# Normalised self-attention over 9,216 positions: all matmuls moved to 64x64 array tiles, scores in plain float32, the program unrolled

## What was changed

All matmuls of the main loop use quarters of the array, 64 rows by 64 columns. Scores of a unit are four plain float32 matmuls with 64 rows of contraction: the normalised input `g` is the moving operand as it is (positions of the first half of a chunk on the lower 64 rows, of the second half on the upper 64), and theta is folded into phi's side, so that the stationary `y` is theta-transposed times phi's output; the part of theta's bias there is the same for all n and drops out of the softmax. The second product is cut by rows: the lower 64 positions of a block for one chunk are issued beside the upper 64 for the chunk before, into the other bank. Ten and eleven chunk turns lie between the scores and the two halves of the second product, and `probs` has 12 chunk slots (36 units). The preparation of the next group's `y` and `v` is one block of 8 matmuls in chunk 5, over ring place 0. The split into high and low parts is gone, GpSimd normalises the next group and `g`, the maxima, sums and factors are computed as before, and all turns are unrolled.

```diff
-        probs = sb("probs", [P, UNITS, CHUNK])
-        x_parts = sb("x_parts", [P, N], F32R)
-        y_high = sb("y_high", [P, 2, G, P], F32R)
-        y_low = sb("y_low", [P, 2, G, P], F32R)
+SLOTS = 12
+LOW_LAG = 10
+UP_LAG = LOW_LAG + 1
+ADD_LAG = UP_LAG + 1
+PREPARE = 5
...
+        probs = sb("probs", [P, SLOTS, G, CHUNK])
+        g = sb("g", [P, NCH, HALF])
...
+        def z_place(c):
+            if c < TAIL:
+                return zbank[:, c % 2, :]
+            at = (c - TAIL) % (2 * RING)
+            return ring[:, at // 2, at % 2 * HALF:(at % 2 + 1) * HALF]
+        def turns(turn):
+            for t in range(TG + 1):
+                turn(t)
...
-                for part in (y_high, y_low):
-                    for h in range(2):
-                        n0 = j * CHUNK + h * HALF
-                        last = nc.tensor.matmul(ring[:, place, h * HALF:(h + 1) * HALF],
-                                                part[:, rep % 2, b, :], x_parts[:, n0:n0 + HALF],
-                                                start=(part is y_high), stop=(part is y_low))
+            def scores(t, k):
+                j, b = k // G, k % G
+                if UNITS * t + k >= RING:
+                    pe.wait_ge(probs_made, UNITS * t + k - RING + 1)
+                if b == 0:
+                    if t % GROUPS == 0:
+                        if t == 0 and j == 0:
+                            pe.wait_ge(g0_ready, 1)
+                        else:
+                            pe.wait_ge(g_ready, (NCH if t else 0) + j)
+                    if t == 0 and j == 0:
+                        pe.wait_ge(yv_read, 2)
+                    if j == PREPARE + 1 and t < TG - 1:
+                        pe.wait_ge(yv_read, 2 * t + 4)
+                    if t == SWAP and j == 1:
+                        pe.wait_ge(mean_made, 2)
+                    if t == SWAP and j == 2:
+                        pe.wait_ge(variance_read, 2)
+                for r in range(2):
+                    rows = slice(r * C, (r + 1) * C)
+                    for half in range(2):
+                        last = nc.tensor.matmul(
+                            ring[half * C:(half + 1) * C, b, r * HALF:(r + 1) * HALF],
+                            y[rows, t % 2, b, half * C:(half + 1) * C], g[rows, j, :], start=True, stop=True)
+                last.then_inc(scores_made, 1)
+            def second_product(row, c, b, first, final):
+                group, j = place(c)
+                rows = slice(row * C, (row + 1) * C)
+                for h in range(2):
+                    last = nc.tensor.matmul(
+                        z_place(c)[h * C:(h + 1) * C, :], v_scaled[rows, group % 2, j, b, :],
+                        probs[rows, c % SLOTS, b, h * HALF:(h + 1) * HALF], start=first, stop=final)
+                return last
+            def second_products(t, j, between):
+                low, up = NCH * t + j - LOW_LAG, NCH * t + j - UP_LAG
+                has_low, has_up = 0 <= low <= LAST, up >= 0
+                if has_low:
+                    group, at = place(low)
+                    if at in v_piece_at:
+                        pe.wait_ge(v_made, len(V_PIECES) * group + v_piece_at[at] + 1)
+                    if low >= 2 and t < TG:
+                        pe.wait_ge(added, low - 1)
+                    if t == TG:
+                        n = low - TAIL
+                        if n < 2 * RING:
+                            pe.wait_ge(probs_made, UNITS * TG - RING + n // 2 + 1)
+                        else:
+                            pe.wait_ge(added, low - 2 * RING + 1)
+                for b in range(G):
+                    if has_low:
+                        last = second_product(0, low, b, b == 0, False)
+                    if has_up:
+                        if b == 0:
+                            pe.wait_ge(z_done, NCH * t + j - LOW_LAG)
+                        last = second_product(1, up, b, False, b == G - 1)
+                    if b == 0:
+                        between()
+                last.then_inc(z_done, 1)
+            def make_yv(t):
+                parity = t % 2
+                if t:
+                    pe.wait_ge(group_ready, t)
+                else:
+                    pe.wait_ge(group0_ready, 1)
+                lower, upper = x_group[0:C, parity, :], x_group[C:P, parity, :]
+                for b in range(G):
+                    for half in range(2):
+                        m0 = b * P + half * C
+                        last_v = nc.tensor.matmul(ring[half * C:(half + 1) * C, 0, b * C:(b + 1) * C],
+                                                  lower[:, m0:m0 + C], WX_T[0:C, :], start=True, stop=True)
+                        if b == 0:
+                            last_y = nc.tensor.matmul(ring[half * C:(half + 1) * C, 0, HALF:HALF + GM],
+                                                      A_T[C:P, :], upper, start=True, stop=True)
+                last_y.then_inc(y_full, 1)
+                last_v.then_inc(v_full, 1)
...
+            def turn(t):
+                for j in range(NCH):
+                    if t < TG:
+                        for k in range(G * j, G * j + G):
+                            scores(t, k)
+                    def between():
+                        if j == PREPARE and t < TG - 1 or t == SWAP and j < 2:
+                            pe.wait_ge(probs_made, UNITS * t + G * j + 1)
+                        if j == PREPARE and t < TG - 1:
+                            make_yv(t + 1)
+                        if t == SWAP and j == 0:
+                            pe.wait_ge(half_stat_made, 2)
+                            mean_over_group(half_stat[:, 1, 0:1], 0).then_inc(mean_full, 1)
+                        if t == SWAP and j == 1:
+                            pe.wait_ge(second_made, 2)
+                            mean_over_group(second[:, 1:2], 0).then_inc(variance_full, 1)
+                    if NCH * t + j >= LOW_LAG:
+                        second_products(t, j, between)
...
+                for j in range(NCH):
+                    if NCH * t + j >= SLOTS:
+                        act.wait_ge(z_done, NCH * t + j - SLOTS + UP_LAG - LOW_LAG + 1)
+                    for b in range(G):
+                        k = G * j + b
+                        act.wait_ge(max_taken, UNITS * t + k + 1)
+                        nc.scalar.activation(probs[:, (NCH * t + j) % SLOTS, b, :], ring[:, b, :], ACT.Exp,
+                                             bias=neg_max[:, t % 2, k:k + 1],
+                                             accum_out=chunk_sum[:, t % 2, k:k + 1]).then_inc(probs_made, 1)
+                act.wait_ge(diff_made, t + 1)
+                nc.scalar.activation(correction[:, :], max_diff[:, :], ACT.Exp).then_inc(correction_made, 1)
...
+            def take_yv(t):
+                parity = (t + 1) % 2
+                dve.wait_ge(y_full, t + 2)
+                nc.vector.tensor_scalar(y[:, parity, :, :].rearrange("p b m -> p (b m)"), ring[:, 0, HALF:HALF + GM],
+                                        y_b, None, ALU.add).then_inc(yv_read, 1)
+                dve.wait_ge(v_full, t + 2)
+                if t > 0:
+                    dve.wait_ge(v_made, len(V_PIECES) * t)
+                nc.vector.tensor_tensor(v[:, parity, :, :], ring[:, 0, 0:G * C].rearrange("p (b c) -> p b c", b=G),
+                                        v_bias.unsqueeze(1).to_broadcast([P, G, C]), ALU.add).then_inc(yv_read, 1)
+            def add_z(t, j):
+                c = NCH * t + j - ADD_LAG
+                group, at = place(c)
+                dve.wait_ge(z_done, NCH * t + j - ADD_LAG + 2)
+                if group >= GROUPS:
+                    dve.wait_ge(acc_loaded[at], 32)
+                if group % GROUPS == SWAP:
+                    ins = nc.vector.scalar_tensor_tensor(acc[:, at, :], z_place(c), W_b, acc[:, at, :],
+                                                         ALU.add, ALU.add)
...
+            def turn(t):
                 for j in range(NCH):
+                    if NCH * t + j >= ADD_LAG:
+                        add_z(t, j)
+                    if t == TG:
+                        if j == 0:
+                            join_sums(TG - 1, (TG - 1) % 2)
+                        continue
+                    for k in range(G * j, G * j + G):
+                        take_max(t, k)
+                        if k == 0 and t:
+                            join_sums(t - 1, (t - 1) % 2)
+                    if j == NCH - 1:
+                        join_maxima(t)
+                    if j == PREPARE and t < TG - 1:
+                        take_yv(t)
+                    if t == SWAP - 1:
+                        dve.wait_ge(stage_loaded, 32 * (j + 1))
+                        nc.vector.bn_stats(bn[:, j, :], stage[:, :]).then_inc(bn_taken, 1)
+                        if j == NCH - 1:
+                            aggregate(1)
+                    if t == SWAP and j == 0:
```

(214 more changed lines are left out.)

532 lines of the change are left out of this document (88 added, 444 removed).

## The program it belongs to

```python
# x: (2, 64, 96, 96) float32; theta, phi, W: 64x64 with biases
def _gn(v, G=32, eps=1e-5):        # group norm, 2 channels a group
    g = v.reshape(B_, G, C_ // G, H_, W_)
    m = jnp.mean(g, axis=(2, 3, 4), keepdims=True)
    s = jnp.var(g, axis=(2, 3, 4), keepdims=True)
    return ((g - m) / jnp.sqrt(s + eps)).reshape(v.shape)

def _L0_conv_ref(frame, ...):      # frame = _gn(x), N = 96 * 96 = 9216
    x = conv1x1(frame, theta_w, theta_b).reshape(B, Cc, N).transpose(0, 2, 1)
    y = conv1x1(frame, phi_w, phi_b).reshape(B, Cc, N)
    scores = jnp.einsum('bnc,bcm->bnm', x, y)
    attn = jax.nn.softmax(scores, axis=1)          # over n
    z = jnp.einsum('bnm,bmc->bnc', attn, x)
    return conv1x1(z.transpose(0, 2, 1).reshape(B, Cc, H, Wd), W_w, W_b)

x = x + _L0_conv_ref(_gn(x), ...)
```

## Baseline

| What | Value |
|---|---|
| Median of 3 runs | 2584.35 us |
| Span of the profiled execution | 2583.8 us |
| PE busy (matmul) | 2548.4 us, 99%, 10,692 instructions |
| PEld busy (weight loads) | 1298.5 us, 50% |
| DVE busy (VectorE) | 2086.9 us, 81% |
| ACT busy (ScalarE) | 1493.8 us, 58% |
| Granted TensorE clock | nine tenths or more in all 40 slices |
| Chain that ended last | PE 96%, DVE 2%, ACT 1%; scores (L395) 48%, second product (L411) 45% |
| Row maximum (L660), mean of one | 1216 ns, x1296 |
| Exponential (L536), mean of one | 1111 ns and 199 ns for its sum, x1296 |

### One profiled run, no edit

One profiled execution on the slowest core, in us unless ns is written; L12 is line 12 of the kernel. 1 busy time (PEld: TensorE's weight loads), 2 busy tenths in 40 slices (PEclk: granted clock), 3 DMA queues, 4 the chain that ended last, 5 costly groups with the idle time before them and its releaser, 6 DMA issues.

```text
span 2583.8 us, 34252 instructions
## 1 busy us (share of the span) xinstructions
PE 2548.4 (99%) x10692; PEld 1298.5 (50%) x10692; DVE 2086.9 (81%) x2687; ACT 1493.8 (58%) x2660; POOL 185.0 (7%) x122
## 2 busy tenths in 40 slices
PE   6999999999999999999999999999999999999998
PEld 3555555555555555555545555555555555555553
DVE  6888788888887788888978888887888888877875
ACT  4655555555555555555565555555555555555553
POOL 2100000000000000000130000000000000000000
PEclk9999999999999999999999999999999999999999
DMA  2000000000000000000130000000000000000001
GB/s 53 4 6 3 3 3 3 6 3 3 3 6 3 3 3 6 3 3 11 48 94 10 4 3 3 6 3 3 3 6 3 3 3 5 4 3 3 0 0 37
DMA packets 16301, 24.21 MB, mean 9 GB/s; under 512 B 3136, under 2 KB 9280, under 8 KB 16272
## 3 DMA queue, kind: packets, MB, share of 16 engines
q1 hardware_dynamic: 15504, 22.43, 3.2%
q10 hardware_dynamic: 624, 1.18, 0.2%
q0 software_dynamic: 144, 0.25, 0.0%
HBM read 19.12 MB, written 4.72 MB: 9 GB/s over the span
## 4 chain that ended last, share of the span: by engine, by line
PE 96%; DVE 2%; ACT 1%; issue 0%; DMA 0%; POOL 0%; SPq 0%; ACTq 0%; POOLq 0%
PE ring L395 48%; PE zbank L411 45%; PE zbank L423 1%; DVE neg_max L660 1%; PE zbank L431 1%; PE ring L375 1%; ACT probs L536 0%; DMA acc<-x 0%; DVE x_parts L625 0%; ACT x_whole L501 0%; POOL x_parts L819 0%; DVE bn L709 0%; DVE g_chunk L592 0%; PE zbank L441 0%; DVE y L585 0%
## 5 line engine op out<-in xcount | busy, mean ns | idle before, releaser
L536 ACT ACTIVATE probs<-ring,neg_max 128x1024 f32<-128x1024 f32 x1296 | 1429.9, 1111 | 1029.9 <-PE zbank L411 1004.3
L660 DVE TENSOR_REDUCE neg_max<-ring 128x1 f32<-128x1024 f32 x1296 | 1505.2, 1216 | 112.0 <-PE ring L395 107.6
L411 PE MATMUL zbank<-probs,v_scaled 128*64 128x512 f32 x5184 | 1207.5, 601 | 3.2 <-DVE v_scaled L695 3.2
L395 PE MATMUL ring<-x_parts,y_high 128*128 128x512 f32 x2592 | 866.9, 415 | 7.3 <-ACT probs L536 5.0
L395 PE MATMUL ring<-x_parts,y_low 128*128 128x512 f32 x2592 | 807.8, 393 | 0.0
L411 PEld LDWEIGHTS zbank<-probs,v_scaled 128*64 128x64 f32 x5184 | 334.5, 136 | 656.2 <-issue 635.9
L395 PEld LDWEIGHTS ring<-x_parts,y_high 128*128 128x128 f32 x2592 | 430.9, 188 | 398.2 <-ACT probs L536 342.6
L395 PEld LDWEIGHTS ring<-x_parts,y_low 128*128 128x128 f32 x2592 | 486.6, 188 | 112.5
L655 DVE TENSOR_TENSOR acc<-zbank,acc 128x512 f32<-128x512 f32 x414 | 285.6, 690 | 316.1 <-PE zbank L411 314.6
L837 POOL TENSOR_TENSOR v_scaled<-v,factor 128x384 f32<-128x384 f32 x96 | 139.7, 1476 | 2242.3 <-DVE factor L698 2242.3
L536 ACT ACTIVATION_READ_ACCUMULATOR probs<-ring,neg_max 128x1 f32 x1296 | 257.3, 199 | 0.0
(11 more groups left out here) (64 smaller groups left out, 312.9 us busy)
## 6 DMA issues: line engine op xcount, KB each, us to landing
x_group<-x SPq DMA_DIRECT2D x96, 96.0 KB, 2.4
g_chunk<-x SPq DMA_DIRECT2D x36, 128.0 KB, 2.7
out<-acc SPq DMA_DIRECT2D x36, 128.0 KB, 2.3
acc<-x SPq DMA_DIRECT2D x18, 128.0 KB, 2.7
acc<-x ACTq DMA_DIRECT2D x3, 384.0 KB, 8.3
acc<-x SPq DMA_DIRECT2D x3, 384.0 KB, 10.4
wide_weights_sb<-wide_weights POOLq DMA_DIRECT2D x1, 129.5 KB, 8.0
theta_half<-theta_T POOLq DMA_DIRECT2D x2, 32.0 KB, 8.0
```

The costliest lines, as they stand in the source:

```text
L395: last = nc.tensor.matmul(ring[:, place, h * HALF:(h + 1) * HALF], part[:, rep % 2, b, :], x_parts[:, n0:n0 + HALF], start=(part is y_high ...
L411: last = nc.tensor.matmul(zbank[h * C:(h + 1) * C, z_bank(rep, ("z", j)), :], v_scaled[:, j, b, :], probs[:, G * j + b, h * HALF:(h + 1) * ...
L536: nc.scalar.activation(probs[:, k, :], ring[:, place, :], ACT.Exp, bias=neg_max[:, rep % 2, k:k + 1], accum_out=chunk_sum[:, k:k + 1]).the ...
L660: nc.vector.tensor_reduce(neg_max[:, rep % 2, k:k + 1], ring[:, ring_place(rep, ("s", k)), :], AX.X, ALU.max, negate=True).then_inc(max_ta ...
```

## Measured

Faster: a run takes 9.9% less time than it did.

The kernel after takes 2329.27 us (median of 4 runs, 2329.21 to 2330.18) against 2584.32 us before: ratio 0.9013, 95% interval 0.9000 to 0.9026. It is 255 us faster, inside the stated range and 14 us above the predicted time.

What follows compares the result with a forecast made beforehand. TensorE was taken to bound the kernel: 432 turns of 5.16 us make 2229 us, plus 53 us for y and v, 25 us start and 10 us for the end and batch change: 2317 us. Predicted 2315 us, between 2265 and 2450 us.

Steps and rivals of the forecast that it cites:

- The main cause: Main loop: TensorE bounds the kernel, and its chunk turn falls from 5.76 us to 5.16 us.
- A turn of six times 0.86 us: Chunk turn: with all four quarters side by side, scores and second product take 0.86 us each; three units make 5.16 us.
- The feared case: Quarters in different rows don't overlap: a turn takes 10.3 us, the kernel about 4500 us; slower was given 0.13.
- the scores' fall to the full rate: Scores of a chunk turn: from 3.03 us to about 2.6 us.
- the change of array shape that disappears: Chunk turn: the array's change of shape, twice a turn, goes; no size of its own was given.
- gains almost nothing: Second product, 2.73 us a turn: two column tiles already run side by side at full rate, so almost no gain.
- VectorE was said to keep the pace: Chunk turn: VectorE's work is 4.6 us, so TensorE still bounds, with 0.5 us to spare.
- The start: Start of the kernel: about 25 us in the sum.
- The block for y and v: Preparation of the new y and v: about 1.1 us in each of 48 groups, 53 us.
- 10 us for the second and third together: Last second products and stores, and waits at the change of batch: another 10 us in the sum.

## Looking back

### Why the prediction was right

The main cause stands as predicted: TensorE was the bound, and its time of a chunk turn fell from 5.76 us, or 5.70 us in many turns, to 5.15 us. Fewer columns are not the reason: the second product is six steps of 0.43 us in either form. What went are two changes of the array's shape a turn, 0.15 us each, and float32r's own pace, 0.23 us a turn. The quarters allow it because four of them run side by side without a gap. The Trainium skill, "TensorE: Matmul & The Clock Gate", Part 3, says that small matmuls at different places in rows and columns run concurrently; the trace agrees, with 24 instructions of 0.43 us in 2.57 us.

**A turn of six times 0.86 us.** It was said that a turn takes 5.16 us if all four quarters overlap. It measured 5.15 us in the trace, and the scores fell from 3.03 to 2.57 us where about 2.6 us had been said. The feared case, that quarters in different rows run one after another and the kernel takes some 4500 us, didn't come.

**Where the 255 us came from.** The prediction named the scores' fall to the full rate and the change of array shape that disappears, without a price for each. Two runs give it. With the second product alone put back to 128x64 column tiles the kernel took 2453.84 us: both stretches of the turn were 2.73 us in place of 2.58 us, so a change of shape costs 0.15 us, and two a turn 125 us in all. The Trainium skill, "TensorEngine Tiling (Array Packing)", Key Properties, says that a change of tiling mode drains TensorE; the runs show a cost at each change, 0.15 us, and not whether a drain makes it. With the scores alone put back to float32r on the full array, which also changes shape twice a turn, the kernel took 2534.22 us, 80 us more: that is float32r's own pace, twelve matmuls in 2.80 us where the same columns take 2.57 us in the quarters. By the turns it is more: 0.23 us in each of the 422 turns that have both stretches are 97 us. Between these two runs some 20 us come back elsewhere, since with the scores put back the preparation of y and v takes 0.3 us a group less and TensorE doesn't wait at the change of batch.

The other 50 us up to 2584 us were not divided by a run; the traces give a part. In the kernel before, the time of a group runs from one preparation of y and v to the next:

```profile
1031.21 0.44 PE L423 MATMUL zbank<-g_parts,phi_high 128*128 128x384 f32 x1
...
1083.33 0.44 PE L423 MATMUL zbank<-g_parts,phi_high 128*128 128x384 f32 x1
...
1135.73 0.44 PE L423 MATMUL zbank<-g_parts,phi_high 128*128 128x384 f32 x1
```

That is 52.26 us a group in the mean. With the scores put back it is 51.83 us, with the second product put back 50.12 us, and in the kernel after 47.27 us. So 5.0 us a group, some 240 us in 48 groups, went inside the groups, and 0.43 us of them, some 20 us in all, belong to the 50 us; waits for a ring place (a weight load of the third unit held 0.22 us by ScalarE in the kernel before) are among them. The rest lies outside the steady groups: the first scores start at 23.8 us and not at 31.7 us, and the matmuls that apply theta, 37 us of TensorE's time over both batches' starts, are gone.

**The second product "gains almost nothing".** True of its matmuls, which already ran two at a time at full rate; its stretch still fell from 2.73 to 2.58 us, and that is the shape's 0.15 us.

**The rest of the program.** Unrolling was given no gain, and has none: the kernel before with its loops unrolled took 2595.21 us, 10.7 us more. VectorE was said to keep the pace at 4.6 us of work a turn; it was busy 4.4 us a turn (710 of 850 us from 1400 to 2250 us), and in the steady turns it waits for TensorE.

**The 14 us that were missed.** The forecast was 2315 us, rounded from a sum of 2317 us, whose smaller terms were off in both directions, so that the small miss is in part luck. The start took 23.8 us instead of 25. The block for y and v costs 0.92 us a group and not 1.1 us, 9 us less in all: from one block to the next, nine turns of 5.15 us and this:

```profile
1188.44 0.27 PE L299 MATMUL ring<-made_weights,x_group 64*64 64x64 f32 x1
...
1235.71 0.27 PE L299 MATMUL ring<-made_weights,x_group 64*64 64x64 f32 x1
```

Three terms were too small. First, the turns before the first second product have only scores, and there VectorE and ScalarE set the pace; timeline of PE at the start:

```profile
31.73 3.39 PE L247 MATMUL ring<-g,y 64*64 64x512 f32 x24 [0.55 <-ACT probs L367]
35.40 3.39 PE L247 MATMUL ring<-g,y 64*64 64x512 f32 x24 [0.29 <-ACT probs L367]
39.08 3.39 PE L247 MATMUL ring<-g,y 64*64 64x512 f32 x24 [0.29 <-ACT probs L367]
```

3.67 us a turn is three maxima of 1.218 us, not 2.58 us of scores; from 31.7 to 46.4 us VectorE was busy 14.1 of 14.7 us. The second product starts at 68.5 us, and from the first scores at 23.8 us that is 44.8 us for 11 turns of scores, 16 us above 11 x 2.58 us. Second, the change of batch cost 9 us (below). Third, after the last scores at 2289.8 us there were 38.6 us to the end, where the sum has eleven second products left, 28.4 us (twelve run, since the two halves lie a turn apart). The prediction had 10 us for the second and third together and nothing for the first. With these, 2317 - 1 - 9 + 16 + 9 + 10 - 10 = 2332 us, and 432 turns 0.01 us shorter take 4 us off: 2328 us, the span of the profiled execution.

### What to carry to other kernels

Where matmuls of two forms alternate, look at the steps at the seam: here every change of the array's shape cost 0.15 us, 5% of a stretch of 2.73 us, and one common shape won it back although no column fewer was streamed. Count packed matmuls by steps, one for as many instructions as there are quarters, and check in the timeline that four fall into one step. When TensorE gets faster, sum the stretches without overlap (first turns, change of batch, last products) apart: they have other bounds, and the whole miss lay in them.

### What the runs showed of the hardware that was not expected

Float32r on the full array took 0.233 us a matmul at 512 columns and, in one run with narrower scores, 0.180 us at 384. The columns are 0.053 us for 128, so 0.02 us a matmul at either length don't go with them. It isn't the full array alone: in a run of the kernel before with its second product on the full array too, six plain float32 instructions of 512 columns on 128x128 took 2.57 us, 0.43 us each, as in the quarters. Whether it belongs to float32r or to short instructions stays open.

GpSimd, working in program order, stopped TensorE at the change of batch. GpSimd's timeline:

```profile
1155.68 2.07 POOL L529 TENSOR_SCALAR g<-stage,mean,rstd 128x512 f32<-128x512 f32 x1 [3.34 <-DMA stage<-x]
1161.15 2.07 POOL L529 TENSOR_SCALAR g<-stage,mean,rstd 128x512 f32<-128x512 f32 x1 [3.40 <-DMA stage<-x]
1163.19 3.37 POOL L551 TENSOR_TENSOR v_scaled<-v,factor 128x192 f32<-128x192 f32 x3
```

And that of PE:

```profile
1154.79 3.05 PE L247 MATMUL ring<-g,y 64*64 64x512 f32 x24
1163.75 5.39 PE L256 MATMUL zbank<-probs,v_scaled 64*64 64x512 f32 x24 [5.91 <-POOL v_scaled L551]
1168.92 3.13 PE L247 MATMUL ring<-g,y 64*64 64x512 f32 x24
```

Nine normalisations, eight of them waiting for one staging buffer to be loaded again, stood ahead of the next group's `v_scaled`, so the second product began at 1163.75 us and not at 1157.4 us. Then the clock; busy us and instructions of PE, PEld, DVE, ACT and POOL by stretch, then the granted clock, DMA share and GB/s:

```profile
1157.00:1163.70 6.70, 0.84 (x8) 0.00 (x0) 2.65 (x3) 3.41 (x6) 3.30 (x4) 0.94 0.26 69
1163.75:1168.90 5.15, 5.15 (x24) 1.53 (x28) 0.00 (x0) 0.00 (x0) 4.44 (x3) 0.50 0.00 0
```

After some 6 us in which TensorE did nothing, the granted clock was 0.50, the 1.2 GHz level, and the same 24 instructions took 5.17 us in place of 2.58 us. Wait and clock, with 0.4 us in the next stretch, make the 9 us. The two come from the trace; no run was made to remove the wait. Where the turn was longer it wasn't there: with the scores alone put back to float32r on the full array, at 5.69 us a turn, GpSimd began `v_scaled` in time, TensorE never waited for it and the granted clock stayed at 1.00.
